# A selective scan that steps over pairs of tokens instead of single tokens

## What was changed

The scan now steps over pairs of tokens. With a pair of decays a0, a1 and inputs b0, b1, the state after the odd token is (a1 a0) s + (a1 b0 + b1). The exponents of the two tokens are summed by TensorE (a "two hot" matrix of levels times a table of exponents) and ScalarE takes the exponential while it moves them out of PSUM. The pair's input depends on the level of the even token and the step (-1, 0, +1) to the odd one, so a table with 32 x 3 rows is built for it and expanded with a one-hot matrix of that combination, in two float16 parts. A scan instruction of 128 x 512 thus covers two old groups (16 per chunk). The odd tokens' output is the state times C, on GpSimd. The even tokens' output needs C times the decay times the state before: a table of C times decay is expanded by TensorE; for 12 of 16 groups ScalarE copies it and GpSimd multiplies, for 4 VectorE multiplies straight from PSUM. What C times the even token's own input gives is a row of another small table. The ring of states is now 4 slots with an even and an odd half each. The level and combination marks are written to DRAM in float16, and the prologue builds the new tables. The hardware loop over chunks 2 to 7 is written out.

The core of the diff (declarations, prologue order and the table building left out):

```diff
-        HRING, ARING = 16, 4
+        ARING, CRING = 3, 2
...
-        xbank, bbank = bank[0:2], bank[2:4] + [misc]
+        abank, cbank, bbank = bank[0], bank[1:3], [bank[3], misc]
...
-        VEC_MULS = [q for q in range(7, GROUPS, 4) if q != 19]
-        POOL_MULS = [q for q in range(GROUPS) if q not in VEC_MULS]
+        VEC_EVEN = [2, 6, 10, 14]
+        POOL_EVEN = [g for g in range(PG) if g not in VEC_EVEN]
...
-        def chunks(eng, body):
-            body(0, True, False, False)
-            body(1, True, True, False)
-            with eng.Fori(2, NCHUNK) as c:
-                body(c, True, True, True)
-            body(NCHUNK, False, True, True)
-            body(NCHUNK + 1, False, False, True)
+        def chunks(body):
+            for c in range(NCHUNK + 2):
+                body(c, c < NCHUNK, 1 <= c <= NCHUNK, c >= 2)
...
 # GpSimd
-            def mul(c, q):
-                pool.wait_ge(scan_done, GROUPS * c + q + 1)
-                if q == POOL_MULS[0]:
-                    pool.wait_ge(x_copied, XPER * c + C_POS + 2)
-                g.tensor_tensor(hslot(q), hslot(q), c_sb, ALU.mult).then_inc(mul_p, 1)
+            def mul_even(c, g_):
+                n_ = PG * c + g_
+                pool.wait_ge(scan_done, n_ + 1)
+                k = evens(POOL_EVEN, n_)
+                pool.wait_ge(ca_copied, k + 1)
+                g.tensor_tensor(segs(even_part(n_))[:, :, 1:], segs(odd_part(n_))[:, :, 0:SEQ // 2 - 1],
+                                segs(caslot(k))[:, :, 1:], ALU.mult).then_inc(even_p, 1)
+
+            def mul_odd(c, g_):
+                ...
+                pair = odd_part(n_).rearrange("p (q k) -> p q k", q=2)
+                g.tensor_tensor(pair, pair, c_sb[c % 2].unsqueeze(1).to_broadcast([P, 2, PAIRS]), ALU.mult).then_inc(odd_p, 1)
...
 # ScalarE
-            def copy_decay(c, q):
-                act.wait_ge(x_ready, XPER * c + xpos(q) + 1)
-                wait(act, scan_done, GROUPS * c + q - (ARING - 1))
-                ...
-                A(dst, src, ACT.Copy).then_inc(x_copied, 1)
+            def decay_a(c, g):
+                n_ = PG * c + g
+                act.wait_ge(a_ready, XPER * c + xpos(g) + 1)
+                wait(act, scan_done, n_ - ARING + 1)
+                A(segs(aslot(n_))[:, :, 1:], segs(abank[:, :])[:, :, 1:], ACT.Exp, scale=-1.0 / ARG_UP).then_inc(a_copied, 1)
+
+            def copy_ca(c, g):
+                n_ = PG * c + g
+                k = evens(POOL_EVEN, n_)
+                act.wait_ge(ca_ready, n_ + 1)
+                wait(act, even_p, k - CRING + 1)
+                A(caslot(k), cbank[n_ % 2][:, :], ACT.Copy).then_inc(ca_copied, 1)
...
 # VectorE
-            def scan(c, q):
-                dve.wait_ge(x_copied, XPER * c + xpos(q) + 1)
-                dve.wait_ge(b_ready, GROUPS * c + q + 1)
-                if q % 4 == 0:
-                    wait(dve, sum_done, 8 * c + q // 4 - HRING // 4 + 1)
-                v.tensor_tensor_scan(hslot(q), aslot(q), bbank[q % 3][:, :], 0.0, ALU.mult, ALU.add).then_inc(scan_done, 1)
-
-            def mul(c, q):
-                ...
-                v.tensor_tensor(hslot(q), hslot(q), c_sb, ALU.mult).then_inc(mul_v, 1)
+            def scan(c, g):
+                n_ = PG * c + g
+                dve.wait_ge(a_copied, XPER * c + xpos(g) + 1)
+                dve.wait_ge(b_ready, n_ + 1)
+                wait(dve, sum_done, (n_ - 4) // 2 + 1)
+                v.tensor_tensor_scan(odd_part(n_), aslot(n_), bbank[n_ % 2][:, :], 0.0, ALU.mult, ALU.add).then_inc(scan_done, 1)
+
+            def mul_even(c, g):
+                n_ = PG * c + g
+                dve.wait_ge(scan_done, n_ + 1)
+                dve.wait_ge(ca_ready, n_ + 1)
+                v.tensor_tensor(segs(even_part(n_))[:, :, 1:], segs(cbank[n_ % 2][:, :])[:, :, 1:],
+                                segs(odd_part(n_))[:, :, 0:SEQ // 2 - 1], ALU.mult).then_inc(even_v, 1)
...
 # TensorE
-            def expand_input(c, q):
-                ...
-                mm(bbank[q % 3][:, :], table[:, TB + q * P:TB + (q + 1) * P], hot_cols(c, 0, CHUNK),
-                   start=True, stop=True).then_inc(b_ready, 1)
+            def expand_ac(c, g):
+                n_ = PG * c + g
+                wait(pe, a_copied, XPER * c + xpos(g))
+                ...
+                for j in range(2):
+                    cols = slice((2 * g + j) * P, (2 * g + j + 1) * P)
+                    half = slice(j * PAIRS, (j + 1) * PAIRS)
+                    a_last = mm(abank[:, half], ac_table[UP, cols], two_marks[:, pairs_of(c)], start=True, stop=True)
+                    c_last = mm(cbank[n_ % 2][:, half], ac_table[LOW, cols], split_marks[:, 0, pairs_of(c)], start=True, stop=True)
+                ...
+            def expand_b(c, g):
+                ...
+                wait(pe, scan_done, n_ - 1)
+                for j in range(2):
+                    cols = slice((2 * g + j) * P, (2 * g + j + 1) * P)
+                    o = bbank[n_ % 2][:, j * PAIRS:(j + 1) * PAIRS]
+                    mm(o, bh_table[:, cols], pair_marks[:, pairs_of(c)], start=True, stop=False)
+                    last = mm(o, bl_table[:, cols], pair_marks[:, pairs_of(c)], start=False, stop=True)
+                last.then_inc(b_ready, 1)
```

More of the change, by code:

```diff
@@ L41 @@
 TILES = CHUNK // P
-COPIES = 3 * LEVELS
+COPIES = 4 * LEVELS
+COMBOS = 3 * LEVELS
+PAIRS = CHUNK // 2
+PG = GROUPS // 2
+NPAIR = NTOK // 2
+TAB_UP = 8.0
+ARG_UP = 256.0
+ARG_MAX = 240.0
 TT = 256
@@ L100, in program @@
         T_N = HID * STATE
-        expA = scratch[0:COPIES, 0:T_N]
-        lev_all = scratch[0:COPIES, T_N:2 * T_N]
+        expA = scratch[:, 0:T_N]
+        lev_all = scratch[:, T_N:T_N + NTOK // 2].bitcast(f16).rearrange("p (two k) -> p two k", two=2)
+        code_all = scratch[:, 6144:7168].bitcast(f16)[0:COMBOS, :]
         QUARTERS = 4
[L105 to L109, removed]
+        QN, QG = T_N // QUARTERS, PG // QUARTERS
+        decay = [scratch[:, 7168 + k * QN:7168 + (k + 1) * QN] for k in range(2)]
+        b_val = [scratch[:, 9216 + k * QN:9216 + (k + 1) * QN][0:COMBOS, :] for k in range(2)]
+        b_own = scratch[:, 11264:12288][0:COMBOS, :]
+        ring = [scratch[:, 12288 + k * 1024:12288 + (k + 1) * 1024] for k in range(4)]
+        first = weights[:, 0:4 * WSEC].bitcast(f32)
+        ac_val = [first[:, k * QN:(k + 1) * QN] for k in range(2)]
+        ac_hi = first[:, 2 * QN:2 * QN + QN // 2].bitcast(f16)
         arena_n = 17472 - FFN - CHUNK
@@ L122, in part @@
             return a if dt == f32 else a.bitcast(dt)
[L126 to L132, removed]
-        HRING, ARING = 16, 4
-        h_ring = [part(0, HRING // 2 * CHUNK), weights[:, (EXPERTS - 1) * 4 * WSEC:].bitcast(f32)]
+        SC, SDX, SCB, SZ, SRB, SHB = [0] + [P + k * HID for k in range(5)]
+        NSMALL = P + 5 * HID
+        SMALL_AT = (0, SDX, SZ, NSMALL)
+        ac_table = part(0, T_N, f16)
+        bh_table = part(0, T_N, f16)[0:COMBOS, :]
+        bl_table = part(0, T_N, f16)[0:COMBOS, :]
+        small_table = part(0, NSMALL, f16)[2 * LEVELS:, :]
+        marks = part(0, NTOK, f16)
+        token_marks = marks[2 * LEVELS:, :]
+        split_marks = token_marks.rearrange("p (k two) -> p two k", two=2)
+        two_marks = marks[0:2 * LEVELS, 0:NPAIR]
+        pair_marks = part(0, NPAIR, f16)[0:COMBOS, :]
+        ARING, CRING = 3, 2
         a_all = part(0, ARING * CHUNK)
+        ca_all = part(0, CRING * CHUNK)
         cz_sb = part(0, 2 * CHUNK)
-        c_sb, z_sb = cz_sb[:, 0:CHUNK], cz_sb[:, CHUNK:]
+        c_sb, z_sb = [cz_sb[:, k * PAIRS:(k + 1) * PAIRS] for k in range(2)], cz_sb[:, CHUNK:]
         v_sb = part(0, 2 * CHUNK)
@@ L151, in program, with segs, even_part, odd_part @@
         y_sb = [part(1, 2 * HID).rearrange("p (s n) -> p s n", s=2) for _ in range(FR)]
[L153 to L158, removed]
+        SEGS = 2 * CHUNK // SEQ
+        def segs(t):
+            return t.rearrange("p (s k) -> p s k", s=SEGS)
+        def even_part(n):
+            return ring[n % 4][:, 0:CHUNK]
+        def odd_part(n):
+            return ring[n % 4][:, CHUNK:]
+        def both_parts(n, j):
+            return ring[n % 4].rearrange("p (two q k) -> p two q k", two=2, q=2)[:, :, j, :]
+        def aslot(n):
+            return a_all[:, (n % ARING) * CHUNK:(n % ARING + 1) * CHUNK]
+        def caslot(n):
+            return ca_all[:, (n % CRING) * CHUNK:(n % CRING + 1) * CHUNK]
         rows4 = sb("rows4", [P, TILES, HID])
@@ L297, in program @@
             sem(f"p_{k}") for k in ("var", "std", "x0", "x0T", "x0Ts", "xs", "x", "z", "xsT", "xsTs", "dbc", "abs", "exp")]
[L298 to L309, removed]
+        p_zc, p_ez, p_eA, p_dtx, p_shift, p_before, p_hot, onehot_ready = [
+            sem(f"p_{k}") for k in ("zc", "ez", "eA", "dtx", "shift", "before", "hot", "onehot")]
+        ident_ready = sem("ident_ready")
+        q_arg, q_decay, q_val, q_hi, q_own, q_before, q_bval, q_bhi, s_val, s_hi = [
```

(142 more changed lines are left out.)

410 lines of the change are left out of this document (200 added, 210 removed).

## The program it belongs to

```python
levels = _compute_levels(token_ids, 32)          # running count of brackets, clipped to 0..31
h = level_emb[levels] * 0.15
# attention part, on the layer norm of h
x_ssm, z = jnp.split(x @ w_in.T + b_in, 2, axis=-1)
dt = softplus(x_ssm @ w_dt.T + b_dt)
Bm, Cm = x_ssm @ w_B.T + b_B, x_ssm @ w_C.T + b_C
def step(s, inp):                                 # s: (batch, 256, 16)
    xt, dtt, bt, ct = inp
    s = exp(A[None] * dtt[..., None]) * s + dtt[..., None] * bt[:, None, :] * xt[..., None]
    return s, sum(s * ct[:, None, :], axis=-1)
y = (scan(step) + D * x_ssm) * silu(z)
h = h + layernorm(y @ w_out.T + b_out + x) * gamma + beta
# expert part: logits, top 2, capacity, gather, two products with gelu, scatter
h = h + moe(layernorm(h))
```

## The kernel as it stood

| | before |
|---|---|
| median of 3 runs | 1039.88 us (1035.77 to 1040.08) |
| span of the profiled execution | 1038.0 us |
| TensorE busy | 763.1 us (74%) |
| VectorE busy | 735.8 us (71%) |
| ScalarE busy | 452.5 us (44%) |
| GpSimd busy | 490.0 us (47%) |
| VectorE busy from 160 to 560 us | 393.1 us |
| VectorE busy from 760 us to the end | 93.8 us of 278 |

### Its profile

The page is one execution under the profiler, slowest core; times in us unless marked ns, Lnnn a source line. Parts: engine busy times, 40 slices in busy tenths (PEclk is TensorE's granted clock), DMA queues, the critical chain, the costliest instruction groups (busy, mean ns, idle before and its releaser), DMA issues.

```text
span 1038.0 us, 18548 instructions
## 1 busy us (share of the span) xinstructions
PE 763.1 (74%) x4824; PEld 450.8 (43%) x4825; DVE 735.8 (71%) x1240; ACT 452.5 (44%) x780; POOL 490.0 (47%) x378
## 2 busy tenths in 40 slices
PE   2153788667667767677576672398999999999995
PEld 1010122212212212222122132287888888888884
DVE  3999999999999999999999985243333333333331
ACT  2453444334335343343343322264655645546551
POOL 2576655575475575674755842212322323223223
PEclk8566775866766667766666565599999999999998
DMA  7999011020030120120200201213332322322322
GB/s 186 290 287 294 28 41 51 30 89 26 30 102 20 41 92 18 53 71 20 85 26 30 78 8 64 84 43 83 48 47 49 51 52 43 49 52 46 47 30 30
DMA packets 63417, 73.16 MB, mean 70 GB/s; under 512 B 5687, under 2 KB 57310, under 8 KB 63200
## 3 DMA queue, kind: packets, MB, share of 16 engines
q1 hardware_dynamic: 51104, 57.28, 19.7%
q0 software_dynamic: 12288, 15.58, 8.9%
HBM read 30.82 MB, written 43.53 MB: 72 GB/s over the span
## 4 chain that ended last, share of the span: by engine, by line
PE 42%; DVE 24%; issue 16%; ACT 3%; DVEq 2%; DMA 1%; POOL 1%; ACTq 0%; POOLq 0%; SPq 0%
PE bank L1449 6%; PE bank L1451 6%; PE bank L1450 6%; DVE weights L966 5%; DVE arena L966 4%; DVE weights L984 3%; PE pre L1466 3%; PE pre L1465 3%; PE pre L1464 3%; PE ybank L1341 2%; PE ybank L1466 2%; PE ybank L1465 2%; PE ybank L1464 2%; DVE bn L988 2%; PE pre L1351 2%
## 5 line engine op out<-in xcount | busy, mean ns | idle before, releaser
L684 ACT ACTIVATE arena<-bank 128x508 f32<-128x508 f32 x256 | 148.4, 591 | 233.8 <-PE bank L1302 133.9
L614 POOL DMA_INDIRECT out<-arena x64 | 100.4, 1569 | 274.1 <-DVE arena L1239 244.6
L580 POOL TENSOR_TENSOR arena<-arena 128x512 f32<-128x512 f32 x112 | 159.7, 1433 | 98.3 <-DVE arena L966 60.7
L580 POOL TENSOR_TENSOR weights<-weights,arena 128x512 f32<-128x512 f32 x96 | 140.6, 1471 | 108.5 <-DVE weights L966 107.1
L1302 PE MATMUL bank<-arena 96*128 (+2 forms) x288 | 136.6, 488 | 58.3 <-DVE arena L886 42.8
L1220 DVE SCALAR_TENSOR_TENSOR arena<-arena 128x512 f16<-128x512 f32 x128 | 88.6, 693 | 121.7 <-ACT arena L781 121.7
L1326 PE MATMUL bank<-arena 96*128 (+1 forms) x176 | 86.6, 499 | 98.5 <-DVE arena L966 49.4
L1449 PE MATMUL bank<-arena,weights 128*128 128x256 f16 x512 | 141.4, 276 | 6.6 <-ACT arena L771 3.4
L1450 PE MATMUL bank<-arena,weights 128*128 128x256 f16 x512 | 140.8, 275 | 0.0
L1451 PE MATMUL bank<-arena,weights 128*128 128x256 f16 x512 | 140.3, 274 | 0.0
L777 ACT ACTIVATE arena<-bank 128x512 f32<-128x512 f32 x128 | 76.8, 600 | 143.2 <-PE bank L1451 139.2
(11 more groups left out here) (202 smaller groups left out, 1408.5 us busy)
## 6 DMA issues: line engine op xcount, KB each, us to landing
dispatch_rows<-weights SPq DMA_DIRECT2D x18, 1192.5 KB, 16.6
arena<-in_w SPq DMA_DIRECT2D x64, 256.0 KB, 2.7
arena<-dispatch_rows SPq DMA_DIRECT2D x33, 265.0 KB, 2.7
out<-rows SPq DMA_DIRECT2D x8, 512.0 KB, 3.9
weights<-in_a_log SPq DMA_DIRECT2D x1, 1536.0 KB, 11.6
weights<-level_scratch SPq DMA_DIRECT2D x1, 1536.0 KB, 8.8
dispatch_rows<-payload,slot_i POOLq DMA_INDIRECT x64, 2.8
out<-arena POOLq DMA_INDIRECT x64, 3.7
```

The source lines that it names most:

```text
L580: g.tensor_tensor(hslot(q), hslot(q), c_sb, ALU.mult).then_inc(mul_p, 1)
L614: g.indirect_dma_start(out=out, out_offset=bass.IndirectOffsetOnAxis(tok_i[s][:, k:k + 1], 0), in_=y_sb[s][:, k, :], in_offset=None, compu ...
L684: A(dst, src, ACT.Copy).then_inc(x_copied, 1)
```

## Forecast, written ahead of the run

VectorE, with GpSimd level after the change, was taken to bound the scan phase: 49 us plus nine for coupling makes 58 a chunk instead of 71; over eight chunks 1040 less about 105 gives 935 us, between 890 and 985.

## Measured

The kernel now needs 4.4% more time.

The changed kernel takes 1084.99 us (median of 4 runs, 1080.79 to 1091.49) against 1038.8 us before (median of 4 runs; the table above has three of them): a ratio of 1.0443 with a 95% interval of 1.0392 to 1.0494. It is slower by about 46 us where a gain of 105 was forecast. The profiled execution of after spans 1089.4 us, that of before 1038.0; the former is the longest of its four, so the profiles differ by 51 us where the medians differ by 46.

A forecast was written before the change was run, and what follows sets the result against it.

The forecast's parts named there:

- a gain of 105: Whole kernel: about 13 us less in each of eight chunks, 104 us, taking 1040 us to 935; faster given 0.93.
- VectorE's work per chunk: Scan phase: 16 of 32 scans and two of six multiplications go, 20.6 us less, leaving VectorE 49 us a chunk.
- I add nine us for that: Each chunk: nine us allowed for tighter coupling of VectorE and GpSimd through the four-scan ring, and for ScalarE's table loads.
- a scan waits for a sum that waits for GpSimd: Scan loop: the ring holds four scans, two blocks, so VectorE and GpSimd are coupled more tightly; within the nine us.
- The sends: GpSimd, each chunk: eight sends of 1.09 us, counted only as work within its 48 us.
- I count it like the rest: Chunk 0: table building may outweigh scan gains, but some prologue work leaves its chain; counted at 13 us less, like others.
- GpSimd and TensorE as next limits: Each chunk: GpSimd at 48 us ends level with VectorE; TensorE pressed at 50 us unless its clock rises.
- the forecast 58: Each chunk: about 58 us instead of 71, from 49 us of VectorE work plus nine us of allowance.
- Table loads: ScalarE in the loop: exponentials alternate with layer norms' square roots, perhaps four loads of 1.28 us a chunk.
- The way to a slower time: Slots not overlapping: scans, GpSimd multiplications and sum run in a row, 79 us a chunk, about 1100 us; slower given 0.05.

## Review

### Why the prediction was wrong

The main cause of the slowdown is that the time which the halved scans freed on VectorE went into waits between engines that each work through a fixed list, and that the change had made these lists tighter in two places. One is the last scatter send of a chunk, moved behind the multiplications of group 13 of 16; the other is the state sum, queued on TensorE behind the expansions of the next group, which need the scan just done or VectorE's multiplication after a scan, with a ring of only four slots. With the sends put two to a group, so that the last goes out in group 9, the changed kernel takes 1030.05 us instead of 1084.99; with the sum ahead of those expansions alone 1044.4; with both 990.8, which is 4.7% less than the kernel before, 1040.23 us when timed beside it. The gains of 55 and 41 us add to 96; both edits together gain 94.

- **VectorE's work per chunk: right.** The forecast was that it would fall from 70 to 49 us. Over a chunk it was busy 70.30 of 71.30 us before and 49.85 of 78.10 after. The two stretches, of before and of after, in the columns stretch, length, busy PE, PEld, DVE, ACT, POOL, granted clock, DMA share, GB/s:

```profile
181.40:252.70 71.30, 50.28 (x193) 16.46 (x186) 70.30 (x112) 27.99 (x53) 45.23 (x34) 0.69 0.17 53
```

```profile
45.50:131.50 86.00, 41.42 (x199) 11.45 (x198) 69.26 (x55) 28.96 (x46) 50.15 (x30) 0.54 0.82 203
196.60:274.70 78.10, 50.58 (x253) 20.20 (x249) 49.85 (x95) 30.69 (x52) 42.87 (x36) 0.61 0.16 48
```

- **"I add nine us for that": the step that failed.** The forecast took the larger of two engine sums and allowed nine us a chunk for their coupling. The engines' work a chunk came out no larger than forecast; the allowance was the term that failed. VectorE stood still for 28.3 of 78.10 us. Such waits cannot be read from busy times; the lists have to be walked. The scan of a group needs a slot, the slot a sum, and the sum its turn on TensorE behind the expansions of the next group. The input expansion, with two banks, needs the scan just done; the decay expansion needs a bank from which, in 4 of 16 groups, VectorE itself multiplies for the even tokens. TensorE stood 22.0 us of 320 for the first and 36.5 for the second. The forecast had written that "a scan waits for a sum that waits for GpSimd"; in those 320 us GpSimd ended only 0.6 us of TensorE's idle time before a sum:

```profile
L1456 PEld LDWEIGHTS ybank<-weights,sel 128*32 128x32 f32 x264 | 6.3, 134 | 14.0 <-issue 13.4 <-POOL weights L610 0.6
```

  The wait of scans on sums was 0.5 us in 320 before and 68.0 after; four more slots for chunks 1 to 6 alone brought it to 2.1 and the kernel to 1031.35 us. The old kernel with its ring cut to the same two blocks lost only 8.4 us (1047.96 against 1039.57); its sums stand behind an expansion that needs the scan three back, not the one just before. So it is the place of the sum and the ring together.
- **The sends: not seen.** The forecast counted eight sends as 8.7 us of GpSimd's time, and their time hardly changed (8 of 1.02 us). What changed was their place in the list: one to a group from group 6, the last now comes behind group 13 of 16; before, it came behind old group 20 of 32, which answers to group 10. ScalarE may write the next chunk's payload (the buffer that the sends read) only when the last send has landed, and it stood for that 36.9 us of 320 (9.4 at the longest), with the exponentials of the next group behind it; the scans had a hole of 15.8 us once a chunk. Moving the sends forward, two to a group, took 10.2 us out of each of chunks 2 to 6 (78.3 to 68.1).
- **Chunk 0, "I count it like the rest": failed.** A gain of 13 us was counted; it went from 70.8 to 86.0 us. VectorE was busy 69.26 us in it after and 67.16 before: the longer building of the tables took what the scans gave, and the waits came on top, 15.9 us of them on the sums. With the sum ahead of the next group's expansions the chunk took 77.5 us, and VectorE was busy 70.0 of them: most of what is left over 58 is its own work.
- **GpSimd and TensorE as next limits: not reached.** GpSimd worked 42.87 us of a chunk against 48 forecast, as its multiplications took 1.16 and 1.29 us and not 1.4. TensorE worked the same 50 us a chunk as before, at a lower granted clock, 0.61 against 0.69 (a mean of stretches at 1.2 and at 2.4 GHz), while it idled more between its pieces of work. At the lower level its work in the loop is longer: the state sum at 385.38 us took 1.94 us at a clock of 0.50, the one at 377.21 us 1.07 at 1.00. Within one kernel the chunks differ little with the clock: in the changed kernel the one at 0.56 took 79.0 us and those at 0.61 78.1 to 78.4; with the sends moved alone, those at 0.62 took 69.4 and those at 0.65 to 0.68 67.2 to 67.5. That is 1 to 2 us a chunk, where 20 are missing to the forecast 58. With sends and sum moved, the clock in chunk 2 was 0.75 and TensorE's busy time 43.20 us, so the clock was higher where the waits were fewer. What it adds by itself was not tried. In these traces TensorE took its matmuls in the order of its list. The Trainium skill, "TensorE: Matmul & The Clock Gate", section "Step-by-step: what each phase is for", says so too: only weight loads are pulled ahead, the "MATMULs themselves stay in program order". The trace agrees: a sum whose operands were ready at 378.23 us started at 385.38.
- **Table loads: foreseen, and small.** Four loads of 1.28 us a chunk came, 23.0 us of ScalarE's 320. What they add to the waits was not tried by itself.
- **The way to a slower time: right in size, wrong in kind.** The forecast named 79 us a chunk and 1100 us, if scans, GpSimd's multiplications and the sum ran one after the other. Chunks of 78.3 us came about, but that the two agree is luck. GpSimd was not the link: it had finished 7.15 us before the sum that waited for its turn. And 10.2 of the 78.3 us were the wait for the sends, which that sum does not hold.

Of the forecast 105 us the best version found here, sends in pairs with a ring of eight slots, brings 50 (989.08 against 1039.57). The rest is mostly chunk 0 (86.0 us where 58 were counted, 28 us), four us more than 58 in each of chunks 2 to 6 (62.0 on the mean, 20 us) and eight us in the last stretch before the experts. No run here separates what remains in them. The traces name candidates: in that best version VectorE waits longest for the router's logits (22.4 us of 320), and TensorE for VectorE's multiplications for the even tokens (46.8 us; 58.3 in the version with sends and sum moved).

### What to carry to other kernels

When a change halves the work of the engine that is busy all the time, the next limit need not be the next busiest engine: write down, for one step, what each instruction waits for and what stands before it in its own engine's list, and look for a loop of waits that closes on the step just done. A consumer that frees a buffer belongs ahead of the producer that needs the newest result, or the buffer needs more slots; either was worth about 40 to 54 us here. Rare work that hangs on the same lists, like eight sends in a chunk, has a deadline too (its place was worth 55 us here), and when the loop around it is made shorter its place has to be counted anew.

### What was not expected of the hardware

Small operations of VectorE on 128 x 4 elements took as long as the multiplication that GpSimd ran at that moment. The same line in the timeline of the changed kernel, beside a multiplication and later without one (columns: start, length, engine, line, operation):

```profile
359.39 1.27 POOL L610 TENSOR_TENSOR weights<-weights,arena 128x512 f32<-128x512 f32 x1
359.40 1.28 DVE L1187 TENSOR_TENSOR top<-top 128x4 f32<-128x4 f32 x1
...
664.27 0.16 DVE L1187 TENSOR_TENSOR top<-top 128x4 f32<-128x4 f32 x1
```

It took 1.28 us instead of 0.16 and ended with GpSimd's. The Trainium skill, "SBUF — State Buffer", section "SBUF: two separate sides", says that a VectorE operation with two SBUF inputs and a GpSimd operation that reads SBUF exclude each other on a shared port pair for the whole instruction. These rows agree. So a multiplication on GpSimd can also lengthen a step of VectorE's routing. The kernel before has such steps too: its operation of line 1111, on 128 x 64 elements, took 0.22 us at the shortest and 1.28 at the median of 8.
